# Rotary sums on VectorE and two heads stacked on 64 rows each for the score matmuls

## The edit

The queries are summed on VectorE too. All eight heads now lie two to 128 rows, plain in one half of the columns and swapped in the other; a rotation is one product of 128 x 1024 into float32 and one sum of 128 x 512. The score matmuls of two heads contract over 64 rows each, on the upper and lower half, and are issued alternately. The scores stand at chunks 4 and 6 and behind down shares 1 and 3. On VectorE the keys come at chunk 1, two query rotations at 2 and 3, the third behind the first quantisation of h; the normalisation and quantisation of x move from chunks 3 and 4 to 4 and 5, and ScalarE's decoding of x from 5 to 6.

```diff
@@ -135,10 +137,11 @@
         xqT = [sb(f"xqT{i}", [128, D], BF16) for i in range(2)]
         qk2 = sb("qk2", [128, 1024], BF16)
         qkraw = sb("qkraw", [128, 1024], BF16)
-        rtv = sb("rtv", [64, 1024], BF16)
-        krot = [sb(f"krot{i}", [128, 1024], BF16) for i in range(3)]
+
+        rtv = sb("rtv", [128, 1024], F32)
+        krot = [sb(f"krot{i}", [128, 512], BF16) for i in range(3)]
         vaug = [sb(f"vaug{i}", [128, 8 * 65], BF16) for i in range(3)]
-        qrot = [[sb(f"qrot{p}_{c}", [128, 1024], BF16) for c in range(3)] for p in range(2)]
+        qrot = [[sb(f"qrot{p}_{c}", [128, 512], BF16) for c in range(3)] for p in range(2)]
         exp_sb = [sb(f"exp{i}", [128, 384], BF16) for i in range(4)]
         expT = [sb(f"expT{i}", [128, 384], BF16) for i in range(4)]
         attn_tm = sb("attntm", [128, 512], BF16)
@@ -164,8 +167,11 @@
         def by_head(ap):
             return ap.rearrange("p (h c) -> p h c", h=NH)
 
-        def per_head(tab):
-            return tab.unsqueeze(1).to_broadcast([tab.shape[0], NH, 128])
+        def both_parts(ap):
+            return ap.rearrange("p (s b n) -> p s b n", s=2, n=128)
+
+        def per_pair(tab):
+            return tab.rearrange("p (s n) -> p s n", s=2).unsqueeze(2).to_broadcast([128, 2, 4, 128])
 
 
         LdC = S("LdC")
@@ -192,7 +198,7 @@
         LdH = [S(f"LdH{i}") for i in range(2)]
 
         Tqk = S("Tqk"); Tv = S("Tv"); Vqk = S("Vqk"); Sqk = S("Sqk"); Vv = S("Vv")
-        LdQ = S("LdQ"); Vrot = S("Vrot")
+        LdQ = S("LdQ"); Vrq = S("Vrq"); Vrk = S("Vrk")
         Tsim = S("Tsim"); Vmax = S("Vmax"); Sx = S("Sx")
         LdE = [S(f"LdE{i}") for i in range(4)]
         Tav = S("Tav"); Vatt = S("Vatt")
@@ -276,7 +282,7 @@
             def turn_q(t):
                 e.wait_ge(Sqk, t + 1)
                 if t:
-                    e.wait_ge(Vrot, t)
+                    e.wait_ge(Vrq, 3 * t)
                 e.dma_start_transpose(out=blocks(qkraw[:]), in_=qk2[:]).then_inc(LdQ, 16)
 
             def turn_h(t, half):
@@ -397,23 +403,25 @@
                 mm.then_inc(Tu, 1)
 
             def scores(tp, h):
+
                 cs = windows(tp)
                 if h == 0:
-                    e.wait_ge(Vrot, tp + 2 if 2 in cs else tp + 1)
+                    e.wait_ge(Vrq, 3 * (tp + 1))
+                    e.wait_ge(Vrk, tp + 2 if 2 in cs else tp + 1)
                     if tp + 1 < NT:
-                        e.wait_ge(Vqk, tp + 2)
-                elif h == 1 and tp + 1 < NT:
-                    e.wait_ge(Vv, tp + 2)
-                elif h >= 4:
-                    e.wait_ge(Sx, 8 * tp + h - 3)
-                elif tp:
-                    e.wait_ge(Sx, 8 * (tp - 1) + h + 5)
+                        e.wait_ge(Vv, tp + 2)
+                if 8 * tp + h >= 4:
+                    e.wait_ge(Sx, 8 * tp + h - 2)
+                cols = slice(h * 64, h * 64 + 128)
                 for c in cs:
-                    mm = e.matmul(out=pS[h % 4][:, c * 128:(c + 1) * 128],
-                                  lhsT=qrot[tp % 2][c][:, h * 128:(h + 1) * 128],
-                                  rhs=krot[(tp + c - 1) % 3][:, h * 128:(h + 1) * 128],
-                                  start=True, stop=True)
-                mm.then_inc(Tsim, 1)
+                    for g in range(2):
+                        part = slice(64 * g, 64 * g + 64)
+                        mm = e.matmul(out=pS[(h + g) % 4][:, c * 128:(c + 1) * 128],
+                                      lhsT=qrot[tp % 2][c][part, cols],
+                                      rhs=krot[(tp + c - 1) % 3][part, cols],
+                                      start=True, stop=True)
+                        if c == cs[-1]:
+                            mm.then_inc(Tsim, 1)
 
             def values(tp, h):
                 cs = windows(tp)
@@ -467,15 +475,15 @@
                 for n in range(8):
                     if t < NT:
                         gate(t, n)
-                    if n >= 4 and tp >= 0:
+                    if n in (4, 6) and tp >= 0:
                         scores(tp, n - 4)
                     if t < NT:
                         up(t, n)
                 if tp >= 0:
                     for s in range(12):
                         down(tp, shares[s], shares[s + 1])
-                        if s < 4:
-                            scores(tp, s + 4)
+                        if s in (1, 3):
+                            scores(tp, s + 3)
                         if s >= 4:
                             values(tp, s - 4)
                 if t + 1 < NT:
@@ -509,9 +517,9 @@
 
             def swap_halves(t):
                 e.wait_ge(Vqk, t + 1)
-                heads = by_head(qk2[:])
-                e.copy(out=heads[:, :, 64:96], in_=heads[:, :, 32:64])
-                e.copy(out=heads[:, :, 96:128], in_=heads[:, :, 0:32]).then_inc(Sqk, 1)
+                plain, swapped = by_head(qk2[:, 0:512]), by_head(qk2[:, 512:1024])
+                e.copy(out=swapped[:, :, 0:32], in_=plain[:, :, 32:64])
+                e.copy(out=swapped[:, :, 32:64], in_=plain[:, :, 0:32]).then_inc(Sqk, 1)
 
             def soften(tp, h):
                 cs = windows(tp)
@@ -539,7 +547,7 @@
                         e.wait_ge(Tg, 8 * t + n + 1)
                         e.activation(out=g_sb[n % 2][:], in_=bank(2 * n + 2), func=AF.Silu,
                                      scale=xst[t % 3][:, 25:26]).then_inc(Ss, 1)
-                        if n == 5 and t + 1 < NT:
+                        if n == 6 and t + 1 < NT:
                             decode_xq(t + 1)
                 if tp >= 0:
                     for h in range(NH):
@@ -671,24 +679,24 @@
                 e.tensor_scalar(out=xb[t % 2][:], in0=xb[t % 2][:], scalar1=stt[:, 27:28],
                                 scalar2=MAGIC, op0=OP.mult, op1=OP.add).then_inc(Vxm, 1)
 
-            def turn_queries(t):
+            def turned(out, tab):
+
+                chained(e.tensor_tensor(out=both_parts(rtv[:]), in0=both_parts(qkraw[:]),
+                                        in1=per_pair(tab[:]), op=OP.mult))
+                settle()
+                return e.tensor_tensor(out=out[:], in0=rtv[:, 0:512], in1=rtv[:, 512:1024], op=OP.add)
+
+            def turn_keys(t):
                 e.wait_ge(LdQ, 16 * (t + 1))
-                for c in range(3):
-                    chained(e.tensor_tensor(out=by_head(qrot[t % 2][c][:]), in0=by_head(qkraw[:]),
-                                            in1=per_head(tabs[f"rq{c}"][:]), op=OP.mult))
-
-            def turn_keys(t):
-                kr = krot[t % 3]
                 if t:
-                    e.wait_ge(Vrot, t)
-                chained(e.tensor_tensor(out=by_head(kr[0:64, :]), in0=by_head(qkraw[0:64, :]),
-                                        in1=per_head(tabs["rk"][0:64, :]), op=OP.mult))
-                chained(e.tensor_tensor(out=by_head(rtv[:]), in0=by_head(qkraw[64:128, :]),
-                                        in1=per_head(tabs["rk"][64:128, :]), op=OP.mult))
-                settle()
-                chained(e.tensor_tensor(out=kr[0:64, :], in0=kr[0:64, :], in1=rtv[:], op=OP.add))
-                settle()
-                e.tensor_copy(out=kr[64:128, :], in_=kr[0:64, :]).then_inc(Vrot, 1)
+                    e.wait_ge(Vrq, 3 * t)
+                turned(krot[t % 3], tabs["rk"]).then_inc(Vrk, 1)
+
+            def turn_query(t, c):
+                e.wait_ge(Vrk, t + 1)
+                if c:
+                    e.wait_ge(Vrq, 3 * t + c)
+                turned(qrot[t % 2][c], tabs[f"rq{c}"]).then_inc(Vrq, 1)
 
             def product(t, n):
                 if t:
@@ -768,8 +776,7 @@
                 else:
                     e.wait_ge(LdQ, 16 * t)
                 e.wait_ge(Tqk, t + 1)
-                e.tensor_tensor(out=by_head(qk2[:])[:, :, 0:64], in0=by_head(pS[0][:]),
-                                in1=by_head(bias[:, 0:512]), op=OP.add).then_inc(Vqk, 1)
+                e.tensor_tensor(out=qk2[:, 0:512], in0=pS[0][:], in1=bias[:, 0:512], op=OP.add).then_inc(Vqk, 1)
 
             def take_v(t):
                 e.wait_ge(Tv, t + 1)
@@ -807,12 +814,12 @@
                             refine(t + 1)
                             normalise_twice(t + 1)
                         if n == 1:
-                            turn_queries(t)
-                        if n == 2:
                             turn_keys(t)
-                        if n == 3 and t + 1 < NT:
+                        if n in (2, 3):
+                            turn_query(t, n - 2)
+                        if n == 4 and t + 1 < NT:
                             normalise(t + 1)
-                        if n == 4 and t + 1 < NT:
+                        if n == 5 and t + 1 < NT:
                             quantise_x(t + 1)
                         if n == 6 and t + 2 < NT:
                             moments(t + 2)
@@ -824,6 +831,7 @@
                     chunk_max(t, 7)
                     h_scale(t)
```

(33 more changed lines are left out.)

## The computation

```python
xn = layernorm(x)                                  # [16, 4096, 1024]
# attention: qk shared, 8 heads of 64, windows of 128 tokens
qk, v = split(layernorm2(xn) @ w_qkv.T)
bq, bk = to_buckets(qk) * dh ** -0.5, look_around(to_buckets(qk))    # window before, own, after
bq = bq * cos(qf) * qs + rotate_half(bq) * sin(qf) * qs
bk = bk * cos(freqs) / scale + rotate_half(bk) * sin(freqs) / scale
attn = softmax(where(mask, NEG, bq @ bk.T))        # 128 x 384 a head and window
out_a = (attn @ look_around(to_buckets(v))) @ w_out.T
# feed-forward with ternary weights, activations quantised by row to 8 bits
h = silu(bitlinear(xn, w_gate)) * bitlinear(xn, w_up)                # 4096 wide
return x + out_a + bitlinear(h, w_down)
```

## Where the time went without the edit

| what | before |
|---|---|
| median of 3 runs | 3640.75 us (3507.13, 3640.75, 3883.5) |
| profiled execution: time, span of the slowest core | 3500.37 us, 3498.8 us |
| granted TensorE clock, every core (mean over the span) | 0.954 |
| busy: PE, PE weight loads, DVE, ACT | 90%, 42%, 72%, 34% |
| PE busy from 1000 to 2000 us; clock there | 992.38 us; 1.00 |
| PE's waits for named work, 380 to 3490 us | transposed exponentials 11.3 us (20 waits), projection's issue 7.7, transposed h 6.3, transposed heads 3.5, keys 1.0 |
| transposition of the exponentials, issue to landing | 2.3 us median |
| the last of a tile's, that of head 7, around 1740 us | issued at 1742.2, values wait until 1745.66 |

### One profiled run, no edit

One profiled execution on the slowest core, in us unless ns is written; L12 is line 12 of the kernel. 1 busy time (PEld: TensorE's weight loads), 2 busy tenths in 40 slices (PEclk: granted clock), 3 DMA queues, 4 the chain that ended last, 5 costly groups with the idle time before them and its releaser, 6 DMA issues.

```text
span 3498.8 us, 54333 instructions; the slowest of 8 cores (3493.6 to 3498.8 us)
## 1 busy us (share of the span) xinstructions
PE 3140.7 (90%) x16812; PEld 1482.1 (42%) x16878; DVE 2526.3 (72%) x4542; ACT 1199.9 (34%) x1729; POOL 0.2 (0%) x4
## 2 busy tenths in 40 slices
PE   2001999999999999999999999999999999999998
PEld 0000444444444444444444444444444444444443
DVE  5998777666777677766776667777777767766674
ACT  0000334333343333333343333433333333433332
POOL 0000000000000000000000000000000000000000
PEclk6555999999999999999999999999999999999999
DMA  7773334443443433333334333344333333433332
GB/s 266 264 264 111 71 74 93 93 91 85 85 94 90 96 81 88 93 90 88 82 94 94 86 85 84 94 90 98 84 85 93 89 91 80 96 93 91 85 78 71
DMA packets 754398, 355.09 MB, mean 101 GB/s; under 512 B 719427, under 2 KB 719556, under 8 KB 751300
## 3 DMA queue, kind: packets, MB, share of 16 engines
q1 hardware_dynamic: 754116, 351.62, 40.6%
HBM read 142.81 MB, written 33.55 MB: 50 GB/s over the span
## 4 chain that ended last, share of the span: by engine, by line
PE 85%; DVE 6%; issue 4%; DMA 3%; SPq 2%; ACT 0%; DVEq 0%; ACTq 0%
PE pF L385 25%; PE pF L395 25%; PE pF L447 22%; PE pS L371 6%; PE pF L455 3%; PE pS L412 2%; DVE wsums L584 2%; DVE stage L602 2%; DVE stage L605 2%; DMA expT<-exp 1%; PE pF L428 1%; SPq L296 1%; DMA stage<-wgT 1%; SPq L304 1%; PE pF L343 0%
## 5 line engine op out<-in xcount | busy, mean ns | idle before, releaser
L447 PE MATMUL pF<-wd,hqT 128*128 128x512 fp8e4 x4096 | 977.3, 380 | 6.3 <-DMA hqT<-hq_b 6.3
L385 PE MATMUL pF<-wg,xqT 128*128 128x512 fp8e4 x4096 | 967.9, 379 | 0.0
L395 PE MATMUL pF<-wu,xqT 128*128 128x512 fp8e4 x4096 | 967.9, 379 | 0.0
L540 ACT ACTIVATE gsb<-pF,xst 128x512 f32<-128x512 f32 x512 | 351.7, 687 | 865.8 <-PE pF L385 858.0
L385 PEld LDWEIGHTS pF<-wg,xqT 128*128 128x128 bf16 x4096 | 400.2, 98 | 484.1 <-issue 0.5
L698 DVE SCALAR_TENSOR_TENSOR h_sb<-pF,xst,gsb 128x512 f32<-128x512 f32 x512 | 382.7, 747 | 276.8 <-ACT gsb L540 158.2
L395 PEld LDWEIGHTS pF<-wu,xqT 128*128 128x128 bf16 x4096 | 389.7, 98 | 424.3
L447 PEld LDWEIGHTS pF<-wd,hqT 128*128 128x128 bf16 x4096 | 358.3, 97 | 324.9 <-issue 8.1
L523 ACT ACTIVATE exp<-pS,nmax 128x384 bf16<-128x384 f32 (+1 forms) x512 | 278.3, 573 | 263.4 <-DVE nmax L746 158.4
L704 DVE TENSOR_REDUCE hst<-h_sb 128x1 f32<-128x512 f32 x512 | 345.8, 676 | 0.0
L746 DVE TENSOR_REDUCE nmax<-pS 128x1 f32<-128x384 f32 (+1 forms) x512 | 281.3, 549 | 56.5 <-DVE pS L742 3.3
(11 more groups left out here) (70 smaller groups left out, 1896.6 us busy)
## 6 DMA issues: line engine op xcount, KB each, us to landing
xb<-x SPq DMA_DIRECT2D x64, 512.0 KB, 3.9
xr<-x SPq DMA_DIRECT2D x64, 512.0 KB, 3.7
y<-xr SPq DMA_DIRECT2D x64, 512.0 KB, 3.4
stage<-wgT SPq DMA_DIRECT2D x11, 2048.0 KB, 18.6
stage<-wuT SPq DMA_DIRECT2D x11, 2048.0 KB, 7.7
stage<-wdT SPq DMA_DIRECT2D x11, 2048.0 KB, 9.2
expT<-exp SPq DMA_TRANSPOSE x512, 2.3
stage<-wqkvT SPq DMA_DIRECT2D x2, 2048.0 KB, 13.5
```

The lines of the kernel that those rows point to most:

```text
L385: mm = e.matmul(out=bank(2 * n + 2), lhsT=xqT[t % 2][:, k * 128:(k + 1) * 128], rhs=wg_sb[:, k, n * 512:(n + 1) * 512], start=(k == 0), st ...
L395: mm = e.matmul(out=bank(2 * n + 3), lhsT=xqT[t % 2][:, k * 128:(k + 1) * 128], rhs=wu_sb[:, k, n * 512:(n + 1) * 512], start=(k == 0), st ...
L447: e.matmul(out=bank(nb), lhsT=hqT[:, k * 128:(k + 1) * 128], rhs=wd_sb[:, k, nb * 512:(nb + 1) * 512], start=(k == 0), stop=False)
L540: e.activation(out=g_sb[n % 2][:], in_=bank(2 * n + 2), func=AF.Silu, scale=xst[t % 3][:, 25:26]).then_inc(Ss, 1)
```

## A guess before measuring

TensorE was taken to bound the kernel. From 3500 us, 115 us of new wait, less 20 us saved on scores, plus 13 us of VectorE shifts gave 3608, rounded to 3610 us; range 3490 to 3730, chance of slower 0.72.

## On the chip

New time over old: 1.0559, so slower.

| | before | with the change |
|---|---|---|
| profiled execution | 3500.37 us | 3696.46 us |
| span of its slowest core | 3498.8 us | 3694.8 us |
| median of 4 runs | 3575.07 us | 3706.64 us (3696.02 to 3994.95) |
| ratio | 1 | 1.0559, 95% interval 1.0542 to 1.0576 |
| TensorE's wait for transposed exponentials | 11.3 us | 137.1 us |

The account below looks back on a forecast made before the run.

Parts of the forecast that it names:

- wait for the last head's exponentials: TensorE, end of a tile: a weighing about 1.9 us later delays their transposition; 1.8 us of new wait a tile, 115 us.
- VectorE's other shifts: Remaining shifts on VectorE, with x quantised one chunk later: 0.2 us a tile, 13 us.
- VectorE's added work: Longer rotations on VectorE: it has idle time for them, but the third stands where the trace is tight, before the first weighing.
- the upper of the prices given: One rotation on VectorE: product between 0.68 and 1.22 us, sum about 0.69 us; 1.4 to 2.0 us with gaps.
- The step that failed first: Score matmuls on TensorE: overlapping 64-row pairs save between 0 and 0.68 us a tile; counted 0.3 us, 20 us in all.
- The way out that the prediction named: Not slower if the landing has the slack in most tiles, or the rotation takes 1.4 us, and pairs overlap fully: about 3456 us.
- the landing: Arrival of the last head's transposed exponentials, which ends TensorE's 0.90 us wait; a few tenths of slack expected in most tiles.

## Looking back

### Why the prediction named the right wait and was too low

The main cause of the slowdown of 5.6% is the third query rotation that the change puts on VectorE ahead of the first weighing of the heads: SyncE issues the transposition of the weighed heads ahead of that of the last head's exponentials, so TensorE waits for those about 2.3 us in nearly every round, 137 us in all against 11 before. With the issue order turned, and nothing else, the changed kernel took 1.0017 times the time before; with the rotation alone moved behind the weighing it took 3556 and 3561 us, some 135 us less than the 3696 us.

Per round of 128 tokens, means of 61 rounds, read from start to start in TensorE's timeline:

| | forecast | measured | x 62 |
|---|---|---|---|
| wait for the last head's exponentials | +2.0 us (1.8 for the rotation, 0.2 for VectorE's other shifts) | 0.24 to 2.26: +2.02 us | 125 us |
| score matmuls with the way in and out and the wait for their banks | -0.3 us | 1.33 to 1.67: +0.34 us | 21 us |
| projection at the lower clock behind the wait | not in the sum | +0.50 us | 31 us |
| not assigned | | +0.21 us | 13 us |

With about 6 us by which the first rounds start later, this makes the 196 us between the profiled executions, 3500 and 3696 us. The prediction's sum added 108. Part of what isn't assigned are waits for the exponentials of the first three heads, 5.8 us in 8 waits.

- That VectorE's added work would be harmless except for the one rotation ahead of the weighing, and that this would come back through the order of the transposition queue, was right in the main. The reason to see it in the profile before was the last value group, already waiting 0.90 us in the round looked at, behind a queue entry that depends on VectorE. The chain after showed it link by link, and three reductions of 2.26 us together at that place, in the kernel before, cost 3.7% with nothing of the change.
- The size of this wait was right as a sum, 2.0 us, by other parts than argued. The rotation took 1.22 + 0.69 us and its gaps, the upper of the prices given. The weighing became later by 2.7 us in all, since the row maxima ahead of it also ended 0.95 us later; 0.7 us of it was slack. The shifts on VectorE had been counted at 0.2 us. With the rotation behind the weighing, 32 us of wait were left.
- The rotation's price has a formula in the Trainium skill, "VectorE: DVE Perf Modes": the section "The TRN2 errata" gives (N + 151) / 0.96 ns for a float32 sum of two tensors. For the sum of 512 elements that is 691 ns, and the trace has 0.69 us. For 1024 elements the same formula makes an estimate of 1224 ns, and the product of two bfloat16 tensors into float32 took 1.22 us: what had been the faster bfloat16 product (0.68 us) fell to float32's pace. Its inputs are still bfloat16 and its result is now float32; the order in which it reads and writes changed as well, and no run changed one of the two alone.
- The step that failed first was that the scores would save 0.3 us a round: they took 0.34 us longer than before. Two matmuls on 64 rows each did overlap, six starting in 0.12 us where three whole ones had taken it. But around the 64-row form the weight loads no longer ran ahead, about 0.2 us a group in and out, a little more than the overlap saves (0.165 us). Over the four groups, each with a way in and a way out, that is 0.14 us lost. With each group issued twice in a row, the six more added only 0.17 us. The other 0.20 us are a wait that the forecast didn't have: the fourth group starts only when the exponential of head 3 has freed its bank, and that exponential waits for a row maximum that VectorE finishes 0.95 us later than before. The trace shows this wait in 59 of 63 rounds; no run changed it alone.
- The term that was missing altogether is what the wait does behind itself. In 18 of 61 rounds the granted clock fell to half after the idle stretch, and the projection took 5.1 us instead of 3.45. With the rotation behind the weighing (waits mostly 0.4 to 0.8 us) or the queue's order turned (none) every projection ran at full clock; with the three reductions in the kernel before, and waits of about 2 us, 12 of 61 did not. Waits of 2.2 us stood before slow and before full-speed projections alike, so which round is hit isn't explained by the wait's length here. The Trainium skill, "TensorE: Matmul & The Clock Gate", section "What's actually happening", names activity as what releases the throttle; the trace agrees so far, that the slow projections stood only behind such waits.
- The way out that the prediction named, slack of 1.5 us or more at the landing and full overlap, wasn't there: the weighing 2.7 us later left 2.0 us of wait.
- The forecast of 3610 us started from the 3500 us of the profiled execution, which later executions of the kernel before bear out (3500 to 3512 us), so it meant 3.1% where 5.6% was measured. It was 86 us short: 41 of them by the scores' sign (20 saved in the forecast, 21 lost), 31 by the clock, the rest by parts not assigned and the start.

### What to carry to other kernels

Before work is added to an engine with idle time, follow what a queue with a fixed order has standing behind that engine's next result: an entry that waits for a late result also holds all entries behind it, and here the entry behind was one for which the bounding engine waited. Turning two entries of such a queue gave back 184 of the 196 us that the change had cost, and 0.5% in the kernel before. Small matmuls on part of the rows should be gathered into few long groups, since each way in and out cost as much as the overlap of six matmuls of 128 columns saves. And work that is taken two at a time needs two free result banks at once: here the last group of a round waited for the second of them.

### What the runs showed of the hardware that had not been expected

- A TensorE that waits some 2.3 us in each round of about 50 us was granted half its clock for about 3.4 us behind the wait in 18 of 61 rounds: 16 matmuls of 512 columns then took 5.1 us instead of 3.45.
- Matmuls on 64 rows in the upper and the lower half of the array start together in pairs, the pairs about 0.06 us apart, where single ones on 128 rows start every 0.055 us; but between forms of different rows the weight loads don't run ahead, about 0.1 us on each side of a group.
- A product of two bfloat16 tensors of 1024 columns took 0.68 us into bfloat16 and 1.22 us into float32.
